# Attention: the transposes of all sixteen steps by halves of the array, those of even steps among full matmuls

### Which function is being tuned?

```
attn = jnp.einsum('bhnd,bhmd->bhnm', q, k) * scale
attn = jnp.where(attn_mask[None, None] == 0, -jnp.inf, attn)
attn = jax.nn.softmax(attn, axis=-1)
o = jnp.einsum('bhnm,bhmd->bhnd', attn, v).transpose(0, 2, 1, 3).reshape(b, n, d)
o = o @ w_proj + b_proj
```

### What was edited?

Each 128x128 transpose becomes two transposes of 64 rows (i = 0, 1), one in each half of the array, each with its own bank as output. A bank then no longer holds one head but 64 query rows of both heads, so that the copies out (`turned`, `turned_into`) use another layout of the same 512 columns. Both banks are complete only at the end of the 16 transposes. The waits for them (`ready_to_turn`) stand in front of the last full matmul before them, or, where there is no fill, at the transposes. `attend_v` waits for both copies before its first matmul and for both low parts before its first low matmul; before, it waited for head a's alone.

```diff
+            def turned(i):
+                return t_bank[i][:].rearrange("p (a m n) -> p a m n", a=2, m=T)
+
+            def turned_into(rows, k, i):
+                first = k % T * P + i * HEAD
+                return rows[:, :, :, first:first + HEAD]
...
-                def turn(b, k):
+                def turn(k):
+
                     for a in range(2):
-                        pe.wait_ge(probs_made, b * 32 + (2 * k + a + 1))
-                        if not (isinstance(b, int) and b * STEPS + k == 0):
-                            pe.wait_ge(ptlo_made, b * 32 + (2 * k + a - 1))
                         for m in range(T):
-                            last = pe.transpose(t_bank[a][:, m * P:(m + 1) * P],
-                                                probs[:, k % 2, a, m * P:(m + 1) * P], ident[:])
-                        last.then_inc(probs_turned, 1)
+                            for i in range(2):
+                                h = slice(i * HEAD, (i + 1) * HEAD)
+                                cols = slice((a * T + m) * HEAD, (a * T + m + 1) * HEAD)
+                                last = pe.transpose(t_bank[i][:, cols], probs[h, k % 2, a, m * P:(m + 1) * P],
+                                                    ident[h, h])
+                    last.then_inc(probs_turned, 2)
+
+                def ready_to_turn(b, k):
+                    if not (isinstance(b, int) and b * STEPS + k == 0):
+                        pe.wait_ge(ptlo_made, b * 32 + 2 * k)
+                    pe.wait_ge(probs_made, b * 32 + (2 * k + 2))
 
                 def attend_v(b, p, last_part, more):
                     for a in range(2):
-                        pe.wait_ge(pthi_made, b * 32 + (8 * p + 7 + a))
+                        if a == 0:
+                            pe.wait_ge(pthi_made, b * 32 + (8 * p + 8))
...
                         for part in (pt_hi, pt_lo):
-                            if part is pt_lo:
-                                pe.wait_ge(ptlo_made, b * 32 + (8 * p + 7 + a))
+                            if part is pt_lo and a == 0:
+                                pe.wait_ge(ptlo_made, b * 32 + (8 * p + 8))
                             for m in range(T):
+                                if a == 1 and part is pt_lo and m == T - 1:
+                                    if p < PAIRS - 1:
+                                        ready_to_turn(b, 4 * p + 4)
+                                    elif more:
+                                        ready_to_turn(b + 1, 0)
...
                     for k in range(STEPS):
-                        turn(b, k)
+                        group, part = divmod(k, T)
+                        filled = group == 0 or (last_part if group == 1 else more)
+                        if k % T and not filled:
+                            ready_to_turn(b, k)
+                        turn(k)
                         if k % 2:
                             for ahead in (k + 2, k + 3):
                                 if ahead < STEPS or more:
                                     scores(b, ahead)
-                        group, part = divmod(k, T)
-                        if group == 0:
-                            v_matmuls(b, BEFORE[part], FILL[part])
-                        elif group == 1 and last_part:
-                            project(b, BEFORE[part], FILL[part])
-                        elif group >= 2 and more:
-                            qk_matmuls(b + 1, 48 * (group - 2) + BEFORE[part], FILL[part])
+                        for first, count in ((0, FILL[part] - 1), (FILL[part] - 1, 1)):
+                            if filled and FILL[part]:
+                                first += BEFORE[part]
+
+                                if count == 1:
+                                    ready_to_turn(b, k + 1)
+                                if group == 0:
+                                    v_matmuls(b, first, count)
+                                elif group == 1:
+                                    project(b, first, count)
+                                else:
+                                    qk_matmuls(b + 1, 48 * (group - 2) + first, count)
                         if part == T - 1:
                             attend_v(b, group, last_part, more)
...
                 def pt_hi_part(b, k):
-                    n = k % T
-                    for a in range(2):
-                        act.wait_ge(probs_turned, b * 32 + (2 * k + a + 1))
-                        act.activation(pt_hi[:, a, :, n * P:(n + 1) * P],
-                                       t_bank[a][:].rearrange("p (m n) -> p m n", m=T), ACT.Copy)\
-                            .then_inc(pthi_made, 1)
+                    for i in range(2):
+                        act.wait_ge(probs_turned, b * 32 + (2 * k + i + 1))
+                        act.activation(turned_into(pt_hi, k, i), turned(i), ACT.Copy).then_inc(pthi_made, 1)
```

More of the change, by code:

```diff
@@ L888, in _ @@
                 scores(0, 2)
-                qk_matmuls(0, 60, 36, begin=True)
+                qk_matmuls(0, 60, 35, begin=True)
+                ready_to_turn(0, 0)
+                qk_matmuls(0, 95, 1, begin=True)
                 pe.wait_ge(l0_utlo_made, 4 * B)
@@ L1013, in pt_lo_part @@
                 def pt_lo_part(b, k, scores_too):
-                    cols = slice(k % T * P, (k % T + 1) * P)
                     for a in range(2):
@@ L1018, in pt_lo_part @@
                             dve.wait_ge(scores_made, b * 32 + (2 * k + 6))
-                        dve.tensor_tensor(pt_lo[:, a, :, cols], t_bank[a][:].rearrange("p (m n) -> p m n", m=T),
-                                          f32(pt_hi[:, a, :, cols]), ALU.subtract).then_inc(ptlo_made, 1)
+                        dve.tensor_tensor(turned_into(pt_lo, k, a), turned(a),
+                                          f32(turned_into(pt_hi, k, a)), ALU.subtract).then_inc(ptlo_made, 1)
                 def qk_lo_part(b, i):
```

### Where does the old version spend its time?

How to read it: one execution, slowest core, us unless ns; L and a number is a source line. 1 busy time by engine, 2 the same in 40 slices (tenths; PEclk the granted TensorE clock), 3 DMA queues, 4 the chain that set the end, 5 groups by cost and what they waited for, 6 DMA issues and landing times.

```text
span 3641.3 us, 65511 instructions
## 1 busy us (share of the span) xinstructions
PE 3570.1 (98%) x19472; PEld 2862.2 (79%) x19472; DVE 2767.0 (76%) x6557; ACT 2225.8 (61%) x4629; POOL 1859.5 (51%) x2559
## 2 busy tenths in 40 slices
PE   8999999999999999999999999999999999999996
PEld 6888888877777777777777777777777777777775
DVE  7666666646778788787777787877778787777777
ACT  4444444436666666666666666666666666666664
POOL 4555555522555555555555555555555454555555
PEclk9999999999999999999999999999999999999998
DMA  6555555541111111111111111111111111111110
GB/s 194 178 179 180 179 178 180 181 133 41 53 46 46 47 48 46 46 49 46 46 46 48 47 46 46 46 46 46 46 47 58 48 46 46 46 46 46 49 55 32
DMA packets 344959, 276.21 MB, mean 76 GB/s; under 512 B 13664, under 2 KB 275808, under 8 KB 344928
## 3 DMA queue, kind: packets, MB, share of 16 engines
q1 hardware_dynamic: 344928, 275.83, 24.6%
HBM read 141.56 MB, written 134.22 MB: 76 GB/s over the span
## 4 chain that ended last, share of the span: by engine, by line
PE 63%; issue 14%; DVE 9%; POOL 8%; ACT 4%; SPq 0%; POOLq 0%; DMA 0%; ACTq 0%; DVEq 0%
PE bank L822 17%; PE bank L805 10%; PE bank L838 10%; PE bank L782 10%; PE bank L771 9%; PE bank L856 6%; POOL xb L302 4%; POOL ub L296 3%; DVE pt_lo L1019 2%; ACT probs L902 1%; DVE o_stats L1045 1%; DVE ot_lo L1041 1%; DVE o L1062 1%; DVE probs L1005 1%; ACT ot_hi L938 1%
## 5 line engine op out<-in xcount | busy, mean ns | idle before, releaser
L902 ACT ACTIVATE probs<-probs,bias_row 128x512 f32<-128x512 f32 x1024 | 728.9, 713 | 488.8 <-DVE bias_row L1005 488.8
L1019 DVE TENSOR_TENSOR pt_lo<-bank,pt_hi 128x512 fp32r<-128x512 f32 x1024 | 667.9, 684 | 96.3 <-ACT pt_hi L910 82.6
L704 POOL TENSOR_SCALAR probs<-probs,inv_sums 128x480 f32<-128x480 f32 (+1 forms) x1024 | 684.8, 682 | 0.0
L1005 DVE CUSTOM_DVE_ANT_0 probs<-bank,mask_bias 128x512 f32<-128x512 f32 x1024 | 661.5, 683 | 0.0
L910 ACT ACTIVATE pt_hi<-bank 128x512 fp32r<-128x512 f32 x1024 | 554.6, 594 | 133.3 <-PE bank L782 130.1
L701 POOL TENSOR_TENSOR probs<-probs,inv_sums 128x32 f32<-128x32 f32 x512 | 122.6, 239 | 994.4 <-DVE inv_sums L1011 990.6
L782 PE MATMUL bank<-ident,probs 128*128 128x128 f32 x4096 | 534.0, 273 | 19.1 <-POOL probs L704 15.4
L782 PEld LDWEIGHTS bank<-ident,probs 128*128 128x128 f32 x4096 | 477.9, 140 | 89.1 <-POOL probs L704 23.5
L822 PE MATMUL bank<-x_hi,w_hi 128*128 128x512 f32 x1024 | 412.6, 403 | 20.5 <-DVE ot L1037 6.4
L822 PE MATMUL bank<-x_hi,w_lo 128*128 128x512 f32 x1024 | 413.0, 403 | 0.0
L822 PE MATMUL bank<-x_lo,w_hi 128*128 128x512 f32 x1024 | 402.4, 393 | 0.0
(11 more groups left out here) (90 smaller groups left out, 7781.1 us busy)
## 6 DMA issues: line engine op xcount, KB each, us to landing
x_in<-in_x_dram SPq DMA_DIRECT2D x32, 1024.0 KB, 5.3
u_beta_rows<-ub SPq DMA_DIRECT2D x32, 1024.0 KB, 4.4
ut_hi<-ut_hi_sb SPq DMA_DIRECT2D x128, 256.0 KB, 4.2
ut_lo<-ut_lo_sb SPq DMA_DIRECT2D x128, 256.0 KB, 3.8
x_hi<-ut_hi SPq DMA_DIRECT2D x128, 256.0 KB, 4.4
x_lo<-ut_lo SPq DMA_DIRECT2D x128, 256.0 KB, 4.6
out_dram<-o SPq DMA_DIRECT2D x128, 256.0 KB, 3.3
ub_row<-u_beta_rows SPq DMA_DIRECT2D x124, 256.0 KB, 2.6
```

The costliest lines, as they stand in the source:

```text
L704: pool.tensor_scalar(probs[:, k % 2, a, cols], probs[:, k % 2, a, cols], inv_sums[:, k % 4, a:a + 1], 0.0, ALU.mult, ALU.add)\
L902: act.activation(probs[:, k % 2, a, :], probs[:, k % 2, a, :], ACT.Exp, bias=bias_row[:, k % 4, a:a + 1], scale=-1.0, accum_out=sums[:, k ...
L1005: dve.tensor_tensor_reduce(probs[:, k % 2, a, :], s_bank[k % 2][a][:], mask_bias[:, k % T, :], -SCALE, 3.0e38, ALU.add, ALU.min, bias_row[ ...
L1019: dve.tensor_tensor(pt_lo[:, a, :, cols], t_bank[a][:].rearrange("p (m n) -> p m n", m=T), f32(pt_hi[:, a, :, cols]), ALU.subtract).then_i ...
```

### What were the times without the change?

| what | value |
|---|---|
| time before, median of 3 | 3643.09 us (3642.55 to 3643.09) |
| the profiled execution's own time | 3643.12 us |
| its span | 3641.3 us |
| TensorE matmul busy | 3570.1 us, 98% |
| VectorE busy | 2767.0 us, 76% |
| ScalarE busy | 2225.8 us, 61% |
| GpSimd busy | 1859.5 us, 51% |
| busy with the transposes, L782 (4096 of 128x128) | 534.0 us |
| from 750 to 3600 us (attention): TensorE / VectorE busy | 2814.75 / 2233.89 of 2850.00 us |
| granted TensorE clock there | 1.00 |

### Faster or slower?

The kernel needs nearly the same time, 0.24% less.

The changed kernel takes 3633.47 us (median of 12 runs, 3631.91 to 3636.47) against 3642.64 us for the kernel before on the same chip: a ratio of 0.9976, 95% interval [0.9967, 0.9985]. It is faster by 9.2 us. The forecast was 3573 us, with a range of 3530 to 3620 us.

What follows compares the result with a forecast made beforehand. TensorE, busy 98% of the span, was taken to bound the attention. Savings of 0.4, 0.05 and 0.1 us make 0.55 us per group of four steps, times 4 groups and 32 graphs 70 us: 3573 us, range 3530 to 3620.

Steps and rivals of the forecast that it cites:

- What the transposes cost TensorE: Attention steps: by halves, one step's transposes take about 0.55 to 0.6 us, against 0.97 us (odd) and 0.79 us (even).
- the second step's 0.4 us: Second step of each group: the passage to half-array scores only moves ahead of the transposes, so about 0.4 us is saved.
- the first step gains nothing: First step of each group: its fill waits for `ot` from the previous product, so no saving arrives.
- the fourth step still saves about 0.1 us: Fourth step: the product with v waits for both copies and low parts, so most saving becomes a wait; about 0.1 us remains.
- the 0.37 us in front of the product's first weight load: Fourth step: the product with v starts at 2006.27 after waiting 0.37 us for `k_lo`; ScalarE's two copies end at 2006.16.
- VectorE as a risk: Projection group: VectorE, busy 20.1 of 22.8 us, might take back some of the saving.
- The slow case: Passages cost 0.3 us in 256 even steps, fourth steps wait, VectorE takes second steps' saving: about 3690 us; slower 0.10.

### Why was the prediction wrong?

The forecast in short: 0.4 us saved in the second step of every group of four, 0.05 us in the third, 0.1 us in the fourth, none in the first, 70 us in all.

**The main cause.** The change brings 9.2 us and not 70, because ScalarE and VectorE need about as long from a step's transposes to the next places where TensorE waits for them as TensorE's own work between the two took before. In the second qk group, from the second step's transposes to the product with v, it was 12.49 us before, all of it TensorE's, and 12.48 us after, with only the two other engines, and the gaps until they start, in the chain between. That the other engines hold the gain was shown by making their copies of the turned blocks lighter in both kernels (after the first graph they leave out two of four blocks): with that, whole transposes took 3607.39 us and halves 3512.20 us, a gain of 95.2 us.

**What the transposes cost TensorE: right.** The forecast was 0.4 us saved in steps whose transposes come before the scores, and 0.05 us or less in the others. With nearly nothing to wait for, with light copies, the second steps went from 5.42 to 5.03 us and the fourth from 6.33 to 5.94 us, the first and third of a values group by 0.02 to 0.03 us. The transposes reach the scores in 0.52 us in place of 0.97 us. Part of that, some 0.1 us, stands in front of them now, as the passage from full matmuls to the half array moved there: the last full matmul starts 0.32 us before the first transpose (2076.38 to 2076.70), and it was 0.23 us before the change. The Trainium skill, page "TensorEngine Tiling (Array Packing)", section "Key Properties", says that a change of the tiling mode drains TensorE; the trace agrees in the direction: 16 transposes by halves are 0.52 us from scores but 0.64 us from a full matmul, 0.12 us more.

**That the second step's 0.4 us arrives in all four groups: the step that failed.** It was taken from the second step alone, and there it did appear, 0.38 to 0.39 us in each group. But the forecast checked the waits only inside the step, and let VectorE "take some back" in the projection group alone, by its busy share. The other engines' work does not begin with a step of TensorE's and end with it: it runs from one step's transposes over two steps to the next bank that must be free. In the steps behind, the waits grew by nearly as much: the third steps of the qk groups went from 5.00 to 5.45 us and from 4.52 to 4.76 us, the first step behind the projection group from 5.92 to 6.40 us. The projection group, where VectorE was to take some back, kept its gain, 0.70 us, and the first qk group right behind it lost 0.70 us. The profile before had the sign: in 30 of the 32 graphs the first qk group already waited for `ot` and for `k_lo` (12.0 us in 60 places between 750 and 3600 us), so those two ways had no slack at all.

**That the first step gains nothing, as its fill waits for `ot`: right in one group of four.** TensorE has that wait only behind the projection group, and there it grew, 0.22 to 0.93 us in the graph shown. The first steps of the other three groups saved 0.03 to 0.17 us.

**That the fourth step still saves about 0.1 us: wrong in sign.** It went from 6.33 to 6.42 us on the mean of the four groups, though in the projection group it did fall, to 6.08 us. The forecast had seen that the product would wait for both heads' copies and would lose the saving of 0.39 us; it did not reckon that the copies would come later than before against TensorE's step (the product began 2.69 us after the transposes in one group, 2.56 us before). It also read the 0.37 us in front of the product's first weight load as a wait for `k_lo`. The product itself waited for nothing in the kernel before: it began 0.33 us after the last scores (2005.94 to 2006.27), just as a fill does that follows scores (2017.97 to 2018.30). The waits for both heads are not the main cause, though. Alone, put into the kernel before, they cost 3 us (ratio 1.0009 [0.9999, 1.0018]). With light copies in the first three steps of each group and full ones in the fourth, the product waited for both and lost 0.5 us between 750 and 3500 us, where it had lost 33.2 us. With whole transposes in the fourth steps alone the ratio to the kernel before was 0.9958 [0.9941, 0.9974], against 0.9976 [0.9967, 0.9985] with halves everywhere: some 6 us, with intervals that overlap.

**VectorE as a risk: the right engine, far too small.** It was taken to matter in the projection group, as it was busy 20.1 of 22.8 us there (a stretch that reaches 1.3 us into the next group; of the group's own 21.7 us it is 19.2). In the stretch that kept its 12.48 us it is busy 9.85 us, 79%, and ScalarE 9.72 us. Neither reads as full, but the work alternates between them: high copy, low subtraction, exponent, q and k copies. Lightening VectorE's subtraction alone, 0.68 to 0.42 us each, gave 3547.94 us, about 85 us less than the changed kernel, and took with it most of the waits that the profile puts down to ScalarE. The Trainium skill, page "Perfetto Trace Analysis", section "Identifying the Most-Contended Engine", says to work first on the engine with the highest occupancy, but to judge TensorE's headroom by model FLOPs utilization and by the busy share of its weight loads, not of its matmuls. The trace agrees with that caution: by matmuls TensorE is busy 98% before and 96% after, by weight loads 79% before and 73% after, with VectorE at 76% both times, and 90.4 us less of matmul busy time brought 9.2 us.

**The slow case and the range.** The forecast's slow case, about 3690 us, rested on passages that cost 0.3 us net in each of 256 first and third steps. That alone is 77 us, which gives 3720 us; what brings it down to 3690 us was not said. No such cost appeared: with light copies the first and third steps of a values group became 0.02 to 0.03 us shorter. The range, 3530 to 3620 us, missed 3633.47 us: its upper end still holds 23 us of gain, and 9.2 us arrived. The chance of 0.83 for a kernel faster by over 0.2% came true by luck: it is 0.24% faster, with an interval of 0.15 to 0.33%, and the gain that was to carry it did not arrive.

**What stays open.** Which of the two qk groups' waits would yield to another order of ScalarE's and VectorE's queues was not tried, nor halves with one head per bank. The waits for the probabilities and the free banks now stand one full matmul ahead of the transposes and cover both heads; this was not tried alone. The profile of the changed kernel lists no wait of TensorE's matmuls for either in a step with a fill, and the kernel with light copies has the same order of waits. The lighter copies leave out half of the turned blocks, so 95.2 us is a measure of what the engines hold back, not a gain to be had as it stands.

### What carries over to other kernels?

Before cutting the busiest engine's work, measure how long the others take from what it releases to where it next waits for them, over as many steps as that way runs, and compare it with the engine's own work between the same two points: what the engine saves counts only as long as its own work stays the longer of the two. Small waits that repeat in every round, here 0.2 us for a bank, are a sign that this slack is zero at that place. If a saving vanishes, make the suspected engines lighter in both kernels and compare the two: the difference is what the change is worth by itself.

### What did the runs show of the hardware?

One core's TensorE turned two banks of 512 columns in 0.52 us with 16 transposes of 64 rows, one half of the array each, against 0.97 us with 8 whole ones, both counted until the scores on halves of the array that follow; of that, 0.38 to 0.39 us reach the step, as the passage in front of the halves costs some 0.1 us. Set among full matmuls, halves gain 0.02 to 0.03 us: with light copies the first and third steps are 5.42 and 4.52 us with whole transposes and 5.40 and 4.49 us with halves. So the gain of halves comes nearly whole where other half-array work stands beside them, and hardly at all where none does.
